# Values of two heads and the work beside attention as half-column matmuls, with the weights of two softmax steps added on VectorE

## The edit

`values` makes a matmul of 64 columns for each head, both into one PSUM bank (`UV`, head 0 on the lower 64 partitions and head 1 on the upper). The sums of the weights are made apart: VectorE adds the exps of two steps (`pair_sum`, into one of three buffers `PR`), and `weights`, three groups later, multiplies the added exps by 64 columns of ones, for each head into a half of the bank `UD`. `queries`, `project`, `mean` and `mean_sq` make every 128-column matmul as two of 64 columns. VectorE's work is put in order by groups, the reciprocal is cut in two halves, and the sums no longer need to be moved across partitions. The bf16 copy of the residual and its square go from VectorE to GpSimd for the first three blocks. The ring of exps has 8 buffers and not 9.

```diff
@@ -22,7 +22,8 @@
 NSTEP = NU * NKC
 NFC = 24
 NHALF = 12
-NP = 9
+NP = 8
+NR = 3
 INV127 = 1.0 / 127.0
 SC_ATTN = 1.0 / 16.0
 EPS = 1e-5
...
@@ -75,17 +80,21 @@
     rb = nc.alloc_sbuf_tensor("rb", [128, 1024], BF16).ap()
     RB = [rb[:, 0:512], rb[:, 512:1024], hid[:, 23552:24064], hid[:, 24064:24576]]
+    pr = nc.alloc_sbuf_tensor("pr", [128, (NR - 1) * 1024], BF16).ap()
     att = nc.alloc_sbuf_tensor("att", [128, 12288], BF16).ap()
     QP = [att[:, i * 512:(i + 1) * 512] for i in range(2)]
     PT = [att[:, 1024 + i * 1024:1024 + (i + 1) * 1024] for i in range(NP)]
+
+    PR = [att[:, 9216:10240]] + [pr[:, i * 1024:(i + 1) * 1024] for i in range(NR - 1)]
     UT = [[att[:, 10240 + p * 512:10240 + (p + 1) * 512] for p in range(NPAIR)],
           [WO[H - 1][:, p * 512:(p + 1) * 512] for p in range(NPAIR)]]
     WD = att
     kva = nc.alloc_sbuf_tensor("kva", [128, T], BF16).ap()
     SILU = [kva[:, i * 512:(i + 1) * 512] for i in range(4)]
-    kvt = nc.alloc_sbuf_tensor("kvt", [128, NKC * 192], BF16).ap()
+    kvt = nc.alloc_sbuf_tensor("kvt", [128, NKC * 64], BF16).ap()
+    ones = nc.alloc_sbuf_tensor("ones", [128, 64], BF16).ap()
     wat = nc.alloc_sbuf_tensor("wat", [128, NPAIR * 1024], BF16).ap()
     msb = nc.alloc_sbuf_tensor("msb", [128, NPAIR * 1024], BF16).ap()
     wgu = nc.alloc_sbuf_tensor("wgu", [128, 4096], BF16).ap()
...
@@ -175,6 +187,16 @@
             load_gate_up(0)
             load_gate_up(1)
+
+            for n in range((NTB - 1) * NCH):
+                tb, o = n // NCH, n % NCH
+                e.wait_ge(v_wo, n + 1)
+                e.wait_ge(p_qp, NPAIR * (tb + 1))
+                e.tensor_copy(xh_at(o, tb), xr_at(o, tb)).then_inc(g_xb, 1)
+                e.wait_ge(g_xb, n + 1)
+                if tb > 0:
+                    e.wait_ge(p_sq, NTB + tb)
+                e.tensor_mul(SQ2[:, o * 512:(o + 1) * 512], xh_at(o, tb), xh_at(o, tb)).then_inc(g_sq, 1)
             e.wait_ge(p_qp, NU)
             load_gate_up(2)
...
@@ -221,14 +243,18 @@
             def mean(n, M, lo=0, hi=NCH):
                 for c in range(lo, hi):
-                    m = e.matmul(M, avg, xh_at(c, n % NTB), start=(c == 0), stop=(c == NCH - 1))
+                    for half in HALVES:
+                        m = e.matmul(M[half, :], avg[:, half], xh_at(c, n % NTB),
+                                     start=(c == 0), stop=(c == NCH - 1))
                 if hi == NCH:
                     m.then_inc(p_mean, 1)
             def mean_sq(n, M, sq, lo=0, hi=NCH):
                 for c in range(lo, hi):
-                    m = e.matmul(M, avg, sq[:, c * 512:(c + 1) * 512], start=(c == 0), stop=(c == NCH - 1))
+                    for half in HALVES:
+                        m = e.matmul(M[half, :], avg[:, half], sq[:, c * 512:(c + 1) * 512],
+                                     start=(c == 0), stop=(c == NCH - 1))
                 if hi == NCH:
                     m.then_inc(p_sq, 1)
...
@@ -300,8 +326,10 @@
                 qb, p = u // NPAIR, u % NPAIR
                 e.wait_ge(v_wat, p + 1)
                 for c in range(lo, hi):
-                    m = e.matmul(M, wat[:, p * 1024 + c * 128:p * 1024 + (c + 1) * 128], xh_at(c, qb),
-                                 start=(c == 0), stop=(c == NCH - 1))
+                    for hd in (0, 1):
+                        o = p * 1024 + c * 128 + hd * 64
+                        m = e.matmul(M[HALVES[hd], :], wat[:, o:o + 64], xh_at(c, qb),
+                                     start=(c == 0), stop=(c == NCH - 1))
                 if hi == NCH:
                     m.then_inc(p_qp, 1)
...
@@ -320,24 +348,37 @@
             def values(s):
+
                 u, kc = s // NKC, s % NKC
                 e.wait_ge(a_exp, s + 1)
                 if u == 0:
                     e.wait_ge(v_kvt, kc // 4 + 1)
                 elif kc == 0:
-                    e.wait_ge(v_uev, 2 * u)
-                P = PT[s % NP]
-                e.matmul(UA, kvt[:, kc * 192:kc * 192 + 128], P[:, 0:512],
-                         start=(kc == 0), stop=(kc == NKC - 1))
-                e.matmul(UB, kvt[:, kc * 192 + 64:kc * 192 + 192], P[:, 512:1024],
-                         start=(kc == 0), stop=(kc == NKC - 1)).then_inc(p_pv, 1)
+                    e.wait_ge(v_uev, u)
+                for hd in (0, 1):
+                    m = e.matmul(UV[hd * 64:hd * 64 + 64, :], kvt[:, kc * 64:(kc + 1) * 64],
+                                 PT[s % NP][:, hd * 512:(hd + 1) * 512],
+                                 start=(kc == 0), stop=(kc == NKC - 1))
+                m.then_inc(p_pv, 1)
+
+            def weights(n):
+
+                e.wait_ge(v_pr, n + 1)
+                if n >= 8 and n % 8 == 0:
+                    e.wait_ge(v_den, n // 8)
+                for hd in (0, 1):
+                    m = e.matmul(UD[hd * 64:hd * 64 + 64, :], ones, PR[n % NR][:, hd * 512:(hd + 1) * 512],
+                                 start=(n % 8 == 0), stop=(n % 8 == 7))
+                m.then_inc(p_den, 1)
             def project(tb, o, M, lo=0, hi=NPAIR):
-                e.wait_ge(v_u, 2 * NPAIR * (tb + 1))
+                e.wait_ge(v_u, NPAIR * (tb + 1))
                 for p in range(lo, hi):
-                    m = e.matmul(M, msb[:, p * 1024 + o * 128:p * 1024 + (o + 1) * 128], UT[tb % 2][p],
-                                 start=(p == 0), stop=(p == NPAIR - 1))
+                    for half in (0, 1):
+                        at = p * 1024 + o * 128 + half * 64
+                        m = e.matmul(M[HALVES[half], :], msb[:, at:at + 64], UT[tb % 2][p],
+                                     start=(p == 0), stop=(p == NPAIR - 1))
                 if hi == NPAIR:
                     m.then_inc(p_wo, 1)
...
@@ -365,6 +406,8 @@
                 elif g == 2:
                     for i in range(4, 0, -1):
                         values(s - i)
+                if u * 8 + g >= 3:
+                    weights(u * 8 + g - 3)
             for g in range(8):
...
@@ -473,7 +517,10 @@
             values(NSTEP - 2)
             values(NSTEP - 1)
-            for n in range(4):
+            gate_up(0)
+            for i in range(3, 0, -1):
+                weights(NSTEP // 2 - i)
+            for n in range(1, 4):
                 gate_up(n)
             tb = NTB - 1
             e.wait_ge(v_var, 2 * NTB - 1)
...
@@ -533,6 +580,7 @@
                 e.wait_ge(p_s, s + 1)
                 if s >= NP:
                     e.wait_ge(p_pv, s - NP + 1)
+                    e.wait_ge(v_pr, (s - NP) // 2 + 1)
                 e.activation(PT[s % NP], PS[s % 2], AF.Exp, scale=SC_ATTN).then_inc(a_exp, 1)
             square(0)
...
@@ -661,29 +713,41 @@
                     e.wait_ge(p_s, (u - 1) * NKC)
                 e.tensor_mul(QP[u % 2], M, RB[u // NPAIR]).then_inc(v_qp, 1)
+            def pair_sum(n):
+
+                e.wait_ge(a_exp, 2 * n + 2)
+                if n >= NR:
+                    e.wait_ge(p_den, n - NR + 1)
+                e.tensor_add(PR[n % NR], PT[2 * n % NP], PT[(2 * n + 1) % NP]).then_inc(v_pr, 1)
+
             def sums(u):
                 e.wait_ge(p_pv, (u + 1) * NKC)
                 if u > 0:
-                    e.wait_ge(v_u, 2 * u)
-                e.tensor_copy(UEV[0], UA).then_inc(v_uev, 1)
-                e.tensor_copy(UEV[1], UB).then_inc(v_uev, 1)
-                e.wait_ge(v_uev, 2 * u + 2)
+                    e.wait_ge(v_u, u)
+                e.tensor_copy(UEV, UV).then_inc(v_uev, 1)
+
+            def weight_sums(u):
+                e.wait_ge(p_den, (u + 1) * 8)
+                if u > 0:
+                    e.wait_ge(v_rden, 2 * u)
+                e.tensor_copy(DEN, UD).then_inc(v_den, 1)
+
+            def one_over(u, half):
+                e.wait_ge(v_den, u + 1)
                 if u >= 2 * NPAIR - 1 and u % NPAIR == NPAIR - 1:
                     e.wait_ge(v_mb, NTB + u // NPAIR)
-                e.tensor_copy(RDEN[0:64, :], UEV[0][64:128, :]).then_inc(v_den, 1)
-                e.tensor_copy(RDEN[64:128, :], UEV[1][0:64, :]).then_inc(v_den, 1)
-                e.wait_ge(v_den, 2 * u + 2)
-                e.reciprocal(RDEN, RDEN).then_inc(v_rden, 1)
+                if u > 0:
+                    e.wait_ge(v_u, u)
+                at = slice(half * 256, half * 256 + 256)
+                e.reciprocal(RDEN[:, at], DEN[:, at]).then_inc(v_rden, 1)
             def attended(u):
-                p = u % NPAIR
-                e.wait_ge(v_rden, u + 1)
+                e.wait_ge(v_rden, 2 * u + 2)
+                e.wait_ge(v_uev, u + 1)
                 if u >= 2 * NPAIR:
                     e.wait_ge(p_wo, (u // NPAIR - 1) * NCH)
-                U = UT[u // NPAIR % 2][p]
-                e.tensor_mul(U[0:64, :], UEV[0][0:64, :], RDEN[0:64, :]).then_inc(v_u, 1)
-                e.tensor_mul(U[64:128, :], UEV[1][64:128, :], RDEN[64:128, :]).then_inc(v_u, 1)
+                e.tensor_mul(UT[u // NPAIR % 2][u % NPAIR], UEV, RDEN).then_inc(v_u, 1)
```

(149 more changed lines are left out.)

## The computation

```python
def reference(...):                       # x: (8, 2048, 1024) float32, one sequence per core
    q = (ln(x) @ Wq.T).reshape(b, t, 8, 256)
    kv_latent = ln(x) @ Wkv_down.T                      # (b, t, 64)
    k = (kv_latent @ Wk_up.T).reshape(b, t, 8, 256)
    v = (kv_latent @ Wv_up.T).reshape(b, t, 8, 256)
    scores = jnp.einsum('bqhd,bkhd->bhqk', q, k) * 256 ** (-0.5)
    out = jnp.einsum('bhqk,bkhd->bqhd', jax.nn.softmax(scores, axis=-1), v)
    x = x + out.reshape(b, t, 2048) @ Wo.T
    w = w_int * (1 / 127)                               # gate, up and down weights
    h = jax.nn.silu(ln(x) @ wg.T) * (ln(x) @ wu.T)      # hidden 3072
    return x + h @ wd.T
```

## Baseline

| | |
|---|---|
| time before, median (range) of 3 | 871.8 us (871.2 to 873.36) |
| the profiled execution | 872.5 us; span of its slowest core 870.2 us, of all cores 862.6 to 870.2 |
| TensorE (PE) busy | 827.1 us, 95% |
| VectorE (DVE) busy | 339.2 us, 39% |
| ScalarE (ACT) busy | 329.4 us, 38% |
| GpSimd (POOL) busy | 54.5 us, 6% |
| span in windows: 180 to 270 us | PE 84.30, DVE 59.53, ACT 75.74 of 90 us |
| span in windows: 500 to 870 us | PE 364.37, DVE 84.37, ACT 34.50 of 370 us |

### Its profile

The page is one execution under the profiler, slowest core; times in us unless marked ns, Lnnn a source line. Parts: engine busy times, 40 slices in busy tenths (PEclk is TensorE's granted clock), DMA queues, the critical chain, the costliest instruction groups (busy, mean ns, idle before and its releaser), DMA issues.

```text
span 870.2 us, 11935 instructions; the slowest of 8 cores (862.6 to 870.2 us)
## 1 busy us (share of the span) xinstructions
PE 827.1 (95%) x3960; PEld 345.9 (40%) x3960; DVE 339.2 (39%) x432; ACT 329.4 (38%) x388; POOL 54.5 (6%) x104
## 2 busy tenths in 40 slices
PE   7688999998999999999999999999999999999998
PEld 2233333332333333344444444444444444444443
DVE  1554446765665875654112112222221121122222
ACT  1356778887888888433111110000111111110000
POOL 8000000000000000011100000000200000000000
PEclk9999999999999999999999999999999999999999
DMA  8999923000000011009631322000571221001223
GB/s 117 163 165 203 236 73 97 2 1 1 1 1 1 1 23 27 2 5 141 98 49 24 49 32 42 1 1 0 74 120 26 48 42 32 1 0 49 98 102 140
DMA packets 25751, 49.77 MB, mean 57 GB/s; under 512 B 1760, under 2 KB 5856, under 8 KB 25696
## 3 DMA queue, kind: packets, MB, share of 16 engines
q0 software_dynamic: 17264, 32.25, 24.6%
q1 hardware_dynamic: 8432, 16.78, 5.7%
HBM read 72.88 MB, written 8.39 MB: 93 GB/s over the span
## 4 chain that ended last, share of the span: by engine, by line
PE 83%; ACT 7%; issue 5%; DVE 2%; DMA 2%; ACTq 0%; POOL 0%; DVEq 0%; POOLq 0%
PE pm L507 19%; PE ps L464 13%; PE ps L469 13%; PE ps L316 6%; PE pu L469 6%; PE pu L464 6%; ACT att L536 6%; PE pu L330 6%; PE pu L332 5%; PE pm L303 3%; PE pm L339 2%; DMA xh<-x 2%; PE pm L224 2%; DVE xh L597 1%; PE pm L273 1%
## 5 line engine op out<-in xcount | busy, mean ns | idle before, releaser
L536 ACT ACTIVATE att<-ps 128x1024 bf16<-128x1024 f32 x256 | 247.5, 1022 | 68.6 <-PE ps L316 67.6
L507 PE MATMUL pm<-hid,att 128*128 128x512 bf16 x768 | 166.1, 379 | 2.4 <-DVE hid L751 2.4
L562 ACT ACTIVATE kva<-ps 128x512 bf16<-128x512 f32 x64 | 38.1, 596 | 248.9 <-PE ps L464 248.9
L507 PEld LDWEIGHTS pm<-hid,att 128*128 128x128 bf16 x768 | 75.0, 98 | 93.5 <-issue 3.4
L316 PE MATMUL ps<-att,kva 64*128 64x512 bf16 x512 | 88.7, 386 | 20.8 <-ACT att L536 16.5
L751 DVE SCALAR_TENSOR_TENSOR hid<-ps,kva 128x512 bf16<-128x512 f32 x64 | 44.0, 691 | 160.0 <-PE ps L469 160.0
L330 PE MATMUL pu<-att,kvt 128*128 128x512 bf16 x256 | 99.4, 388 | 1.7 <-ACT att L536 1.6
L332 PE MATMUL pu<-att,kvt 128*128 128x512 bf16 x256 | 98.5, 385 | 0.0
L777 DVE TENSOR_TENSOR xr<-pm,xr 128x512 f32<-128x512 f32 x64 | 44.3, 692 | 124.2 <-PE pm L507 124.2
L316 PEld LDWEIGHTS ps<-att,kva 64*128 64x128 bf16 x512 | 27.0, 93 | 93.3 <-issue 87.3
L464 PE MATMUL ps<-xh,wgu 128*128 128x512 bf16 x256 | 60.5, 379 | 0.0
(11 more groups left out here) (98 smaller groups left out, 643.5 us busy)
## 6 DMA issues: line engine op xcount, KB each, us to landing
xr<-x SPq DMA_DIRECT2D x4, 2048.0 KB, 17.7
out<-xr SPq DMA_DIRECT2D x7, 1024.0 KB, 4.5
att<-wd POOLq DMA_DIRECT2D x24, 256.0 KB, 12.1
xh<-x POOLq DMA_DIRECT2D x4, 1024.0 KB, 28.2
xr<-wq POOLq DMA_DIRECT2D x8, 512.0 KB, 42.9
hid<-wo POOLq DMA_DIRECT2D x8, 512.0 KB, 68.2
wgu<-wg POOLq DMA_DIRECT2D x12, 256.0 KB, 4.1
wgu<-wu POOLq DMA_DIRECT2D x12, 256.0 KB, 4.9
```

The lines of the kernel that those rows point to most:

```text
L507: m = e.matmul((M0, M1)[i % 2], WD[:, c * 1024 + o * 128:c * 1024 + (o + 1) * 128], hid_at(c, tb), start=(c == 0), stop=(c == NHALF - 1))
L536: e.activation(PT[s % NP], PS[s % 2], AF.Exp, scale=SC_ATTN).then_inc(a_exp, 1)
L562: e.activation(SILU[n % 4], GU[n % 3][0], AF.Silu, scale=INV127).then_inc(a_silu, 1)
```

## Timing with the edit

The kernel now needs 1.8% more time.

The changed kernel takes 886.8 us (median of 4 runs, 885.19 to 888.3) where the kernel before takes 871.5: a ratio of 1.0178, interval 1.016 to 1.0196. It is slower by about 15 us.

A forecast was written before the change was run, and what follows sets the result against it. It took TensorE and ScalarE to nearly tie in attention; 871.8 us less 11 (half of TensorE's saving) and 3 (VectorE's queues), plus 2 lost on VectorE, gave about 860 us, range 846 to 876.

The forecast's parts named there:

- the half-column pairs: Values matmuls on TensorE: a step's two half-column matmuls run at the same time, so two steps fall from 0.86 to 0.43 us.
- the case of 0.30 us a pair: TensorE: half-column pairs don't overlap fully; 700 pairs lose 60 us, less the 27, about 900 us; slower had chance 0.17.
- say 2 us lost: VectorE in attention: 88 us of sums against about 45 taken away, under the span but full in units with centring; 2 lost.
- I expect half, about 11 us: Attention: with two score buffers TensorE stalls once its own work is short, so only half its saving arrives, about 11 us.
- 22 us of its own time: TensorE in attention: 27 us less over 128 pairs, of which some 700 other pairs return about 5 us.
- the 12 that the prediction's sum held: Whole kernel: 871.8 less 11 arriving from TensorE and 3 from VectorE's queues, plus 2 lost on VectorE, about 860 us.
- 3 us for copies and squares taken out of VectorE's queue: VectorE's queue: copies and squares no longer stand in front of evictions, a gain of 3 us.
- Feed-forward is unchanged: The feed-forward part: no change in time, so no term for it in the sum.

## Afterwards

### Why the prediction was wrong

The prediction was 860 us, 846 to 876; the changed kernel took 886.8 us, the kernel before 871.5.

**It priced the half-column pairs rightly, and the runs bear it out.** The prediction took a pair of half-column matmuls to cost one full matmul, 0.215 us, and gave the case of 0.30 us a pair as the strongest way to a slower kernel. A pair costs 0.21 to 0.23 us in the trace of the changed kernel, and with half-columns everywhere but no adds on VectorE, the kernel took 871.0 us, ratio 1.0 (0.9987 to 1.0013) to the kernel before. The kernel is slower for another reason than the one that was feared. The Trainium skill ("TensorE: Matmul & The Clock Gate", Part 3) says in one place that a weight load overlaps with running matmuls only where the groups of rows differ, which would make pairs that share all rows dear; in another place of the same part it also allows it for loads into the background weight buffer. The first doesn't hold here: sixteen half-column matmuls in a run, each with its own weights, take 1.92 us, eight full ones 1.89.

**The step that failed is "say 2 us lost" for VectorE.** The prediction weighed VectorE's work (88 us of adds against 45 us taken away), found that it fits in the span, and put a price on its load alone. It didn't ask when, in a unit, its results would be there. The main cause of the slower kernel is that date. TensorE makes the sums of weights three groups behind the exps, so VectorE copies them in group 2 of the next unit and not in group 0 (5.3 us behind the copy of the values), and its reciprocal is cut in two with other groups' work between. The chain from the values' copy to the attended values took 11.95 us where it took 7.3. It ended 2.8 us after TensorE had reached the projection that reads them, instead of 2.5 us ahead of it (both in the first unit of block 2). TensorE waited about 3 us in the first unit of each of three blocks, ScalarE up to 4.2 us, and the three units together took 12.3 us more; two last units of a block took 3.8 us more, where the prediction had 2 us in all. The projection waited for all four pairs of heads of its block, though its first half reads only the first two. With that wait made exact, and nothing else, the kernel took 876.4 us, 10.5 us less. With the sums of weights and the chain a group earlier as well it took 867.3 us: TensorE's wait for VectorE's copy of the mean, in the last unit of a block, goes too (21.3 to 19.6 us a unit), and this corrected kernel is 0.4% faster than the kernel before (ratio 0.996, 0.9945 to 0.9975).

**By an estimate, the clock took about as much as the waits themselves.** In the first unit of block 2 TensorE is idle from 216.6 to 219.5 us, and from 218.8 us on its granted clock is 0.5, that is 1.2 GHz, for 6.8 us: four half-column matmuls take 1.06 us in place of 0.60. Behind the first unit and until the last exp, 13.7 to 23.9 us of each core are at the lower clock, in the kernel before 3.4 to 10.2 us, and with the exact wait 3.4 to 6.8. On the slowest core the exact wait took 12.0 us off the first units of the three blocks: 5.5 us were TensorE's waits for VectorE's products (8.8 to 3.3 us), and 17 us less at the lower clock are worth an estimated 5.5 to 7.5 us, at 1.1 to 1.5 us for every 3.4 us, the difference between cores with and without such a stretch in the same unit. No run changed the clock without the wait, so the split is an estimate.

**"I expect half, about 11 us" was too much as well.** The prediction had TensorE save 22 us of its own time and took half of it to arrive. The ordinary units, in the middle of a block, went from 17.9 or 18.1 us to 17.7, at most 0.4 us each, though TensorE has eight times 0.215 = 1.7 us less to do in one. ScalarE's 16 exps alone are 16.4 us of the unit, and with two score buffers TensorE can't run far ahead of them. With exps of 768 columns in place of 1024 the unit fell to 16.1 us and the corrected kernel from 867.3 to 849.1 us. So even with the waits at the chain gone, the change is worth 4 us and not the 12 that the prediction's sum held. Its 3 us for copies and squares taken out of VectorE's queue, which now run on GpSimd, and the ring of 8 exps in place of 9 weren't tested by themselves; the corrected kernel has both, so neither explains the 15 us.

**"Feed-forward is unchanged" was wrong by 3.4 us.** The part behind the last exp grew from 514.6 to 518.0 us. Making the last sums before the first gate matmuls didn't shorten it (867.6 us against 867.3), so the late chain isn't the reason. The traces show three parts. Changes of form around six runs of half-column matmuls (projections and means) take 0.22 us each, 1.3 us. The last three pairs of sums, made between gate matmuls, take about 0.8 us. And on five of the eight cores TensorE is at the lower clock for 3.2 to 3.4 us in the first gate matmuls, behind a wait of 2.16 us for the last exp that was 1.56 before: eight of them take 3.12 us in place of 1.89. Those cores need 517.9 to 518.3 us behind the last exp, the three others 516.6 to 516.8. The Trainium skill ("TensorEngine Tiling (Array Packing)", Key Properties) says that a change of tiling mode drains the engine, and the trace agrees: 0.31 us from a half-column pair to a full matmul, 0.21 between half-column pairs.

**Too much work on VectorE isn't the cause.** The corrected kernel does all the adds and is 19.5 us faster than the changed one; no run that computes everything was clearly faster. The adds themselves are worth something: the kernel without them took 871.0 us, the corrected one with them 867.3.

### What to carry to other kernels

When work moves to an engine that has room, check not only its busy share but the time at which each result is wanted: compare the end of the chain with the turn of its first consumer in the other engine's queue; here 2.5 us of slack were spent unseen. A wait that was broader than the data it guards cost nothing while there was slack and 10.5 us when there was none, so make such waits exact first. Count a wait of TensorE twice, too: here the lower clock behind it took, by estimate, about as much again. And what a pass saved on TensorE is worth is read from the shortest possible unit of its partner: with ScalarE at 16.4 of 18 us, 1.7 us less on TensorE gave 0.2 to 0.4.

### What the runs showed of the hardware

- Two half-column matmuls, each with its own weights and its own moving data on all 128 rows, run in about the time of one full matmul: 0.21 to 0.23 us a pair against 0.215 us (sixteen in a run 1.92 us, eight full ones 1.89).
- A change from half-column to full matmuls adds about 0.1 us (0.31 against 0.21).
- 3.4 us of TensorE at the lower clock (granted 0.5) lengthened a unit of attention by 1.1 to 1.5 us, by cores of the same execution with and without it (18.0 and 19.1 us before the change, 18.4 and 19.7 with the exact wait, 16.8 and 18.3 in the corrected kernel).
- VectorE's add of 128x1024 mostly takes 0.63 to 0.69 us, but single ones up to 1.26 us in the changed kernel, and GpSimd's copy of 128x512 between 0.61 and 1.12 (median 0.875; 0.609 in the kernel without the adds). The long ones were seen where both work at once (the add of 1.09 us at 306.68 us beside GpSimd's product at 306.18). The Trainium skill ("SBUF — State Buffer", Summary) says that of an operation of VectorE with two inputs in SBUF, as the add has, and one of GpSimd that reads SBUF, the later one waits until the first is done; these durations fit that, but no run separated it. On the mean of the adds, 729 ns against a median of 684, it is little.
